# One product stage exchanged bank by bank instead of two banks at a time

**Trace summary.** One profiled execution on the slowest core, in us unless ns is written; L12 is line 12 of the kernel. 1 busy time (PEld: TensorE's weight loads), 2 busy tenths in 40 slices (PEclk: granted clock), 3 DMA queues, 4 the chain that ended last, 5 costly groups with the idle time before them and its releaser, 6 DMA issues.

```text
span 690.3 us, 11256 instructions
## 1 busy us (share of the span) xinstructions
PE 638.3 (92%) x4776; PEld 191.3 (28%) x4776; DVE 534.7 (77%) x513; ACT 282.2 (41%) x208; POOL 431.0 (62%) x452
## 2 busy tenths in 40 slices
PE   0558999999999899999999899999999899999978
PEld 0222233232232232233232232233232222222222
DVE  0857877878978887878978887878978797789950
ACT  2314746719406755747606564746701110000011
POOL 0777777777777777777777777777777776000000
PEclk9989999999999999999999999999999999999987
DMA  7895232031004031141004022000000000000000
GB/s 168 205 224 184 41 52 39 14 75 14 15 14 75 15 61 30 15 70 19 14 15 75 14 46 45 14 15 14 15 14 14 14 14 12 1 2 1 1 0 0
DMA packets 26305, 28.74 MB, mean 42 GB/s; under 512 B 9808, under 2 KB 19116, under 8 KB 26000
## 3 DMA queue, kind: packets, MB, share of 16 engines
q1 hardware_dynamic: 9704, 20.17, 13.4%
q0 software_dynamic: 14336, 7.37, 7.1%
q10 hardware_dynamic: 2216, 0.50, 0.4%
HBM read 27.99 MB, written 0.01 MB: 41 GB/s over the span
## 4 chain that ended last, share of the span: by engine, by line
PE 89%; SPq 4%; DVE 2%; DMA 2%; issue 2%; ACT 1%; DVEq 0%
PE t_ps L511 39%; PE h_ps L524 31%; PE misc_ps L487 8%; PE misc_ps L559 4%; PE misc_ps L496 3%; SPq L216 2%; DMA hot_ids_sb<-in_hot_ids 2%; PE t_ps L559 1%; PE misc_ps L550 1%; DVE products L424 1%; PE t_ps L550 1%; PE misc_ps L567 1%; DVE z_cat L437 1%; DVE sq_sb L430 1%; SPq L230 0%
## 5 line engine op out<-in xcount | busy, mean ns | idle before, releaser
L424 DVE TENSOR_TENSOR products<-t_ps,windows 128x1024 f32<-128x1024 f32 (+1 forms) x440 | 489.3, 1169 | 104.1 <-PE t_ps L511 103.9
L275 POOL DMA_INDIRECT x_nat<-in_tbl,ids_sb x448 | 430.8, 962 | 151.9 <-issue 135.9
L511 PE MATMUL t_ps<-windows,w_sb 32*128 32x512 f32 x1680 | 298.2, 642 | 11.7 <-DVE products L424 5.6
L524 PE MATMUL h_ps<-products,dw_sb 128*16 128x512 f32 x1680 | 233.1, 603 | 0.0
L511 PEld LDWEIGHTS t_ps<-windows,w_sb 32*128 32x128 f32 x1680 | 98.4, 184 | 165.7 <-issue 122.7
L301 ACT ACTIVATE one_hot<-hot_ids_h,c_sb 125x2048 bf16<-125x2048 f16 x54 | 107.4, 1990 | 0.0
L487 PE MATMUL misc_ps<-one_hot,hot_parts 125*32 125x512 bf16 x1152 | 76.5, 398 | 32.2 <-DVE one_hot L410 31.4
L306 ACT ACTIVATE one_hot<-one_hot 125x2048 bf16<-125x2048 bf16 x54 | 103.1, 1909 | 1.3
L524 PEld LDWEIGHTS h_ps<-products,dw_sb 128*16 128x16 f32 x1680 | 28.6, 94 | 167.9 <-issue 97.0
L313 ACT ACTIVATE windows<-misc_ps 128x512 f32<-128x512 f32 x12 | 7.1, 596 | 127.0 <-PE misc_ps L487 127.0
L487 PEld LDWEIGHTS misc_ps<-one_hot,hot_parts 125*32 125x32 bf16 x1152 | 35.2, 100 | 79.6 <-issue 59.5
(11 more groups left out here) (31 smaller groups left out, 83.3 us busy)
## 6 DMA issues: line engine op xcount, KB each, us to landing
hot_ids_sb<-in_hot_ids SPq DMA_DIRECT2D x11, 1024.0 KB
x_nat<-in_tbl,ids_sb POOLq DMA_INDIRECT x448
products<-in_tbl SPq DMA_DIRECT2D x12, 125.0 KB
dw_sb<-in_dw SPq DMA_DIRECT2D x4, 310.0 KB, 14.7
w_sb<-in_w_rows SPq DMA_DIRECT2D x1, 1088.0 KB, 23.2
a<-in_hot_ids SPq DMA_DIRECT2D x1, 1024.0 KB
w_sb<-in_w_rows SPq DMA_DIRECT2D x1, 832.0 KB, 19.5
w_sb<-in_w_rows SPq DMA_DIRECT2D x1, 640.0 KB
```

What stands on the lines that cost most here:

```text
L275: pool.indirect_dma_start(x_nat[:, g - HOT_GROUPS, t, f * E:(f + 1) * E], None, tables[field][:, :], bass.IndirectOffsetOnAxis(ap=ids_sb[: ...
L424: dve.tensor_tensor(products[:, m % RING, first:2, :], t_ps[:, m % SLOTS, first:2, :], window(b, w).unsqueeze(1).broadcast_to([P, 2 - firs ...
L511: last = pe.matmul(t_ps[:, m % SLOTS, s % 2, :], w_sb[s * E:(s + 1) * E, i * P:(i + 1) * P], window(b, g)[s * E:(s + 1) * E, :], start=Tru ...
L524: last = pe.matmul(h_ps[QUAD * s:QUAD * s + D, :], dw_sb[:, UNITS_BEFORE[i] + at, :], products[:, m % RING, s % 2, :], start=(i == int(s = ...
```

**Starting point.**

| what | value |
| --- | --- |
| median of 3 runs | 694.08 us |
| the profiled execution: its time, its span | 692.16 us, 690.3 us |
| granted clock, mean of the span | 0.978 |
| TensorE matmuls busy | 638.3 us (92%) |
| VectorE busy | 534.7 us (77%), 513 instructions |
| ScalarE busy | 282.2 us (41%) |
| GpSimd busy | 431.0 us (62%) |
| the chain of waits, share of the span | TensorE 89%, VectorE 2% |
| first and last multiply start | 54.1 us, 661.0 us |

**Task.**

```python
e = stack([tbl_f[ids[:, f]] for f in range(40)], axis=1)
t = einsum('bpe,pef->bpf', e[:, idx_i, :], W)
p = einsum('bpf,bpf->bp', t, e[:, idx_j, :])
h = p @ dense_w + dense_b
z = (h - mu) * rsqrt(var + 1e-3) * gamma + beta
x = concatenate([z, dense_ctx], axis=1)
y = relu(relu(x @ W_top1 + b_top1) @ W_top2 + b_top2) @ W_top3
```

**Modification.** The slots become six of one bank, the ring twelve products of one unit. For each unit there is one row matmul with its own wait and its own semaphore increment, and one multiply 512 wide. The counts that other engines wait for are told in units. The final MLP addresses the same banks by their new index, and the staging area of the tables is two products in place of one pair.

```diff
@@ -41,10 +41,8 @@
 TILES_BEFORE = [g * (g + 1) // 2 for g in range(GROUPS + 1)]
 UNITS_BEFORE = [sum(len(m) for m in TILE_MOVERS[:i]) for i in range(NT + 1)]
 UNITS = UNITS_BEFORE[NT]
-HALVES = 2
-SLOTS = 3
-RING = 6
-TILE_RING = RING // HALVES
+SLOTS = 6
+RING = 12
 CONTRACT_LAG = 2
 PIECES = (0, 6, 15, 28, 45, NT)
 DW_PIECES = (0, 15, NT)
@@ -118,7 +116,7 @@
         dw_sb = sb("dw_sb", [P, UNITS, D])
         windows = sb("windows", [P, 2 * HOT_GROUPS + COLD_GROUPS, BS])
         x_nat = sb("x_nat", [P, COLD_GROUPS, BT, GROUP * E])
-        products = sb("products", [P, RING, 2, BS])
+        products = sb("products", [P, RING, BS])
         one_hot = sb("one_hot", [P, CHUNKS, GROUP, BS], BF16)
         hot_ids_sb = sb("hot_ids_sb", [P, GROUP, BS], I32)
         hot_ids_h = sb("hot_ids_h", [P, 2, GROUP, BS], F16)
@@ -155,7 +153,7 @@
         def window(b, g):
             return windows[:, g + HOT_GROUPS * (b % 2) if g < HOT_GROUPS else g + HOT_GROUPS, :]
 
-        t_ps = ctx.enter_context(nc.psum_tensor("t_ps", [P, SLOTS, 2, BS], F32))
+        t_ps = ctx.enter_context(nc.psum_tensor("t_ps", [P, SLOTS, BS], F32))
         h_ps = ctx.enter_context(nc.psum_tensor("h_ps", [P, BS], F32))
         misc_ps = ctx.enter_context(nc.psum_tensor("misc_ps", [P, BS], F32))
 
@@ -206,6 +204,10 @@
                 return CHUNKS * q + c + 1
             return CHUNKS * HOT_GROUPS + DVE_CHUNKS * (q - HOT_GROUPS) + c - ACT_CHUNKS + 1
 
+        def tile_of(u):
+            b, at = divmod(u, UNITS)
+            return NT * b + sum(before <= at for before in UNITS_BEFORE[1:])
+
         def mlp_count(b, stage):
             return len(MLP_FILLS) * b + MLP_FILLS.index(stage) + 1
 
@@ -309,13 +311,13 @@
             def evacuate_hot(b, k):
                 act.wait_ge(looked_up, BITES * (HOT_GROUPS * b + k + 1))
                 if b >= 2:
-                    act.wait_ge(multiplied, HALVES * NT * (b - 1))
+                    act.wait_ge(multiplied, UNITS * (b - 1))
                 act.activation(window(b, k), misc_ps[:, :], ACT.Copy).then_inc(windows_ready, 1)
 
             def evacuate_cold(b, g):
                 act.wait_ge(transposed, COLD_GROUPS * b + g - HOT_GROUPS + 1)
                 if b:
-                    act.wait_ge(multiplied, HALVES * (NT * (b - 1) + TILES_BEFORE[GROUPS - 1] + g + 1))
+                    act.wait_ge(multiplied, UNITS * (b - 1) + UNITS_BEFORE[TILES_BEFORE[GROUPS - 1] + g + 1])
                 act.activation(window(b, g), misc_ps[:, :], ACT.Copy).then_inc(windows_ready, 1)
 
             def copy_h(b):
@@ -411,18 +413,15 @@
                                   const("rows", c)[0:HOT_P, :], None, ALU.is_equal).then_inc(dve_hot, 1)
 
             def multiply(b, i):
-                n = NT * b + i
                 g, w = TILES[i]
                 if w == 0:
                     dve.wait_ge(windows_ready, WINDOW_NO[b, g] + 1)
-                if n >= TILE_RING:
-                    dve.wait_ge(contracted, n - TILE_RING + 1)
-                for half in range(HALVES):
-                    m = HALVES * n + half
-                    dve.wait_ge(t_ready, m + 1)
-                    first = max(TILE_MOVERS[i][0] - 2 * half, 0)
-                    dve.tensor_tensor(products[:, m % RING, first:2, :], t_ps[:, m % SLOTS, first:2, :],
-                                      window(b, w).unsqueeze(1).broadcast_to([P, 2 - first, BS]),
+                for at in range(len(TILE_MOVERS[i])):
+                    u = UNITS * b + UNITS_BEFORE[i] + at
+                    if u >= RING:
+                        dve.wait_ge(contracted, tile_of(u - RING) + 1)
+                    dve.wait_ge(t_ready, u + 1)
+                    dve.tensor_tensor(products[:, u % RING, :], t_ps[:, u % SLOTS, :], window(b, w),
                                       ALU.mult).then_inc(multiplied, 1)
 
             def norm(b):
@@ -497,32 +496,28 @@
                 last.then_inc(transposed, 1)
 
             def interact(b, i):
-                n = NT * b + i
                 g, w = TILES[i]
                 if b == 0 and i in PIECES:
                     pe.wait_ge(weights_in[PIECES.index(i)], 16)
                 if w == 0:
                     pe.wait_ge(windows_ready, WINDOW_NO[b, g] + 1)
-                for half in range(HALVES):
-                    m = HALVES * n + half
-                    if m >= SLOTS:
-                        pe.wait_ge(multiplied, m - SLOTS + 1)
-                    for s in range(max(TILE_MOVERS[i][0], 2 * half), 2 * half + 2):
-                        last = pe.matmul(t_ps[:, m % SLOTS, s % 2, :], w_sb[s * E:(s + 1) * E, i * P:(i + 1) * P],
-                                         window(b, g)[s * E:(s + 1) * E, :], start=True, stop=True)
-                    last.then_inc(t_ready, 1)
+                for at, s in enumerate(TILE_MOVERS[i]):
+                    u = UNITS * b + UNITS_BEFORE[i] + at
+                    if u >= SLOTS:
+                        pe.wait_ge(multiplied, u - SLOTS + 1)
+                    pe.matmul(t_ps[:, u % SLOTS, :], w_sb[s * E:(s + 1) * E, i * P:(i + 1) * P],
+                              window(b, g)[s * E:(s + 1) * E, :], start=True, stop=True).then_inc(t_ready, 1)
 
             def contract(b, i):
-                n = NT * b + i
-                pe.wait_ge(multiplied, HALVES * (n + 1))
+                pe.wait_ge(multiplied, UNITS * b + UNITS_BEFORE[i + 1])
                 if i == 0 and b:
                     pe.wait_ge(h_copied, b)
                 if b == 0 and i in DW_PIECES:
                     pe.wait_ge(dense_in[DW_PIECES.index(i)], 16 * GROUP)
                 for at, s in enumerate(TILE_MOVERS[i]):
-                    m = HALVES * n + s // 2
+                    u = UNITS * b + UNITS_BEFORE[i] + at
                     last = pe.matmul(h_ps[QUAD * s:QUAD * s + D, :], dw_sb[:, UNITS_BEFORE[i] + at, :],
-                                     products[:, m % RING, s % 2, :], start=(i == int(s == 0)),
+                                     products[:, u % RING, :], start=(i == int(s == 0)),
                                      stop=(i == NT - 1 - int(s == 0)))
                 last.then_inc(contracted, 1)
 
```

More of the change, by code:

```diff
@@ L144, in hot_stage @@
         def hot_stage(k):
-            return products[0:HOT_P, k, :, :].rearrange("p u b -> p (u b)")
+            return products[0:HOT_P, 2 * k:2 * k + 2, :].rearrange("p u b -> p (u b)")
         def hot_part(k, part):
@@ L338, in mlp @@
                     act.wait_ge(mlp_filled, mlp_count(b, stage))
-                    act.activation(a1[:, c, :], t_ps[:, c // 2, c % 2, :] if final else misc_ps[:, :], ACT.Relu,
+                    act.activation(a1[:, c, :], t_ps[:, c, :] if final else misc_ps[:, :], ACT.Relu,
                                    bias=const("b1", c)).then_inc(a1_ready, 1)
@@ L343, in mlp @@
                     act.wait_ge(mlp_filled, mlp_count(b, stage))
-                    act.activation(a2[:, m, :], t_ps[:, 2, m, :] if final else misc_ps[:, :], ACT.Relu,
+                    act.activation(a2[:, m, :], t_ps[:, 4 + m, :] if final else misc_ps[:, :], ACT.Relu,
                                    bias=const("b2", m)).then_inc(a2_ready, 1)
@@ L549, in mlp @@
                         take_misc((stage, b))
-                    pe.matmul(t_ps[:, c // 2, c % 2, :] if final else misc_ps[:, :], w1_sb[:, c * P:(c + 1) * P],
+                    pe.matmul(t_ps[:, c, :] if final else misc_ps[:, :], w1_sb[:, c * P:(c + 1) * P],
                               z_cat[:, b % 2, :], start=True, stop=True
@@ L558, in mlp @@
                         take_misc((f"middle_{M1 * m + M1 - 1}", b))
-                    last = pe.matmul(t_ps[:, 2, m, :] if final else misc_ps[:, :],
+                    last = pe.matmul(t_ps[:, 4 + m, :] if final else misc_ps[:, :],
                                      w2_sb[:, c, m * P:(m + 1) * P], a1[:, c, :], start=(c == 0), stop=(c == M1 - 1))
```

**Estimate beforehand.** The prediction took VectorE's multiplies to bound plain full tiles and TensorE those beside MLP, lookup or transpose pieces. Longer multiplies, 13 us, less 3 us from finer hand-over made +10 us: 704 us, range 695 to 713.

**Outcome.** Slower: a run takes 1.1% more time than it did.

The changed kernel takes 701.8 us (median of 4 runs, 697.54 to 703.99) against 693.62 us before (4 runs, 693.04 to 694.25). The ratio is 1.011, 95% interval 1.006 to 1.016: slower by 4 to 11 us. The four runs of the changed kernel spread with the granted clock: 703.99 us at a mean of 0.966, 702.46 and 701.13 us at 0.971, 697.54 us at 0.980. One execution of the kernel before, in the batch of the last two experiments, took 1530.72 us and enters no ratio.

The account below looks back on a forecast made before the run.

Parts of the forecast that it names:

- the sum: Whole kernel: 13 us for longer multiplies less 3 us from finer hand-over, +10 us; chance of slower 0.80.
- Four narrow steps are 2.42 us against 2.29 us: VectorE in full tiles: steps of 0.605 us cost 0.13 us more than two wide ones; three-unit tiles pay 0.07 us.
- About 110 of 220 tiles pay it: Tiles without a VectorE idle gap pay 0.13 us each, 14 us; some 20 diagonal tiles take 1 us off.
- Tiles that TensorE limits hide the extra: In the other 110 tiles the extra multiply time lies inside VectorE's mean idle gap of 0.94 us.
- The finer exchange gives back about 3 us: VectorE starts after the first row matmul pair, slots free sooner: 0.1 us for some 30 starts of VectorE-bound stretches.
- The way to the other side: Coarse exchange limits plain tiles; single-bank hand-overs recover a tenth of 103.9 us idle time: 684 us; chance of faster 0.12.
- Waits between row matmuls could break their overlap: On TensorE where it limits: some 0.05 us for each of 220 tiles, a bigger loss, to 715 us.

Follow-up runs that it names:

- the last two experiments: Dummy matmuls filling TensorE's gap: kernel before with two 512-wide multiplies per half, ratio 1.0091; changed kernel with 486-column multiplies, ratio 0.9879, both to the unfilled kernel before.

**Why the prediction was right, and where it was not.**

The main cause of the slowdown is the pace of VectorE in the tiles that VectorE limits. With the two narrow multiplies put in alone, without the single-bank exchange, the kernel took 705.19 us against 694.0 us, 1.55% more. With dummy matmuls in TensorE's idle gap behind the normalisation, which keep the clock at its upper level there, the same step cost 1.7%. Where nothing stands beside it, a tile of four units stepped 2.29 us before and 2.39 us after. The exchange of single banks gives some of it back: with it alone, at the old pace of VectorE, the kernel took 690.53 us.

- *Predicted 704 us, slower, with 695 to 713 us as the range.* Measured 701.8 us, 8.2 us more than before, where +10 us was forecast. The direction was right. That the size came so close is in part luck: the price of the narrow multiplies was put too high, the gain of the exchange rests on a wrong reason, and some of the 8.2 us is a clock that the sum does not hold (below).
- *Four narrow steps are 2.42 us against 2.29 us, 0.13 us for a full tile.* The mechanism held and the size was a little off: 2.39 against 2.29 us, 0.10 us. The step of 0.605 us was taken from one pair of multiplies; a run of 33 gives 0.598 us. The wide step of 1.145 us, 9.16/8, counts the last of eight multiplies at its full length; the starts step 1.14 us.
- *About 110 of 220 tiles pay it, 14 us.* In the traces with the gap filled, 82 steps between tiles are longer by 0.04 to 0.16 us, and narrow multiplies alone cost 9.9 us between tile 10 of the first block and the last tile (11.7 us by the run times). Counting the tiles before which VectorE never idles overstated the tiles that it limits. A tile can have no gap because VectorE is still working off what TensorE filled ahead; that is the likely reason, read from the traces and not tested.
- *Tiles that TensorE limits hide the extra.* Right: beside the MLP a tile stepped 3.10 us before and 3.11 us after.
- *The finer exchange gives back about 3 us, because VectorE starts after the first pair of row matmuls instead of the second; storage is unchanged.* The size was near (3.0 to 4.4 us by the run times, 3.4 to 5.1 us in the traces with the gap filled), the reason was not, and this is the step that failed. The first multiply follows a tile's first row matmul by 1.245 us before and 1.229 us after (medians over the tiles that VectorE waited for), so VectorE gains 0.02 us a start where 0.1 us was assumed: the eight recorded row matmuls of a tile take 0.59 us each and lie within 1.14 us, side by side. The gain lies in tiles of three units instead, 17 of the 18 steps that became shorter by 0.2 us or more. Six banks stayed six banks, but such a tile had taken two slots of two banks and left one bank empty; in slots of one bank it takes three. TensorE can then run ahead: the tile stepped 2.30 us before and 2.05 us after, and a gap of 0.51 us on VectorE behind it was gone. That the empty bank is the reason is read from where the gain lies; no run changes the empty bank alone.
- *The way to the other side: the plain tiles are limited by the coarse exchange, and 10 us come back.* The exchange does give something back, 4.4 us at the old pace, but four-unit tiles with nothing beside them step 2.28 us with it and 2.29 us without, and VectorE's rate takes 10.8 us.
- *Waits between row matmuls could break their overlap.* Not seen: the row matmuls of a tile that TensorE limits hold the chain for 1.07 us in both kernels. The Trainium skill says on its page TensorE: Matmul & The Clock Gate, section The cost: per-tile semaphore tail, that the signals of concurrent matmuls serialise. Here the first multiply, which needs only the first signal, follows the first row matmul by 1.24 us with two signals in the tile (304.27 - 303.03) and by 1.23 us with four (309.55 - 308.32). No run here measures the later signals by themselves.

Not foreseen at all was the clock. In the profiled execution of the changed kernel the granted clock of 20 us around the normalisation was 0.74, 0.83 and 0.83, against 1.00, 0.91 and 0.91 before, and 7.8 of the 11.8 us between the two spans lie there. It isn't what makes the change slow: with dummy matmuls in the gap, which bring all these windows to 1.00, the kernel before gained 5.4 us and the changed one 5.6 us, and they stood at 688.96 and 695.44 us. But it is part of the measured 8.2 us. Executions of nearly the same mean clock differ by 4 to 7 us: 701.13 and 702.46 us against 696.72 us at 0.971; 697.54 us at 0.980 against 691.51 to 693.36 us at 0.978; with the gap filled, 693.40 to 695.44 us against 688.86 us at 0.983. The traces with the gap filled put 4.7 us into the loop. So the change itself costs some 5 to 6 us, an estimate from these, and the rest is the lower clock of the executions measured. Whether the changed kernel falls into longer low stretches more often than the kernel before is open: the mean clock of its four executions was 0.966 to 0.980, and 0.971 to 0.978 in 18 of the kernel before.

The Trainium skill, page VectorE: DVE Perf Modes, section The TRN2 errata, says that latency of SBUF is exposed between instructions, so that many small tiles pay it each. The multiplies read one operand from SBUF, and these traces agree that each instruction has a fixed price: two multiplies of 512 step 2 x 0.598 = 1.20 us, one of 1024 steps 1.14 us, 0.05 us for each instruction more. What the price consists of they don't show.

**What to carry to other kernels.**

Before splitting an instruction for a finer hand-over, compare the steps of back-to-back instructions at both widths, and look whether the consumer would really start sooner: where its producers run side by side, as the row matmuls do here, it starts only 0.02 us sooner. Count the tiles in which the slower engine really sets the step of its neighbour, by the starts of the neighbour's work and not by missing gaps. Ask what a slot holds when a tile is short: an empty bank in a fixed pair is lost run-ahead. This part of the gain might be had with wide instructions kept, which was not tried here. When two traces differ by a low stretch of TensorE's clock, level the clock in both kernels, or compare executions of equal clock, before blaming the change.

**What the runs showed of the hardware that was not expected.**

- A full stop of TensorE of 1.4 to 1.9 us inside the busy loop was followed by 3 to 10 us at 1.2 GHz in five of six cases in the traces of before and after, and not in the sixth, with a stop of 1.91 us. The Trainium skill says on its page TensorE: Matmul & The Clock Gate, Part 1, that the low level is the default and that activity releases it; the trace agrees, since 1.5 us of dummy matmuls in the gap kept the windows of 20 us around it at 1.00, three in the kernel before and three in the changed one.
- Those dummy matmuls, whose weights are zero, made the kernel before faster by 0.78% (ratio 0.9922; the medians are 688.96 and 694.0 us).
- A contraction of eight recorded instructions took 1.05 us at the upper level and 1.91 us at the lower.
